# Three of each group's four row gathers wait for a later event, in both stages of a graph network

## What was changed

`gather_groups` gets a list of three pairs, one for each of the columns 1 to 3, of a semaphore and a number of groups. Before each of these gathers GpSimd waits until that semaphore has counted the group that frees the slot, moved by that number; the counts are constants, since the gathers are written out. The first column waits as before. In the first stage the three events are the update of the node sums of group g-10, the masks of group g-6 and the hidden layer of group g-7; in the second they are the turned weights of g-7, the sum of both sides of g-4 and the logits of g-5.

```diff
-def gather_groups(pool, k, r, table, s_freed):
+def gather_groups(pool, k, r, table, s_freed, paces):
 
     for g in range(k.groups):
         u = g % U
         rows = -(-(k.E - g * EG) // J) if g == k.E // EG else P
         after(pool, s_freed, g + 1 - U)
         for j in range(J):
+            if j:
+                s_pace, later = paces[j - 1]
+                after(pool, s_pace, g + 1 - U + later)
             pool.indirect_dma_start(out=r.got[u][0:rows, j, :], out_offset=None, in_=table,
                                     in_offset=bass.IndirectOffsetOnAxis(ap=k.src_t[0:rows, g, j:j + 1], axis=0)
                                     ).then_inc(r.s_got[u], 16)
...
-            gather_groups(pool, k, r, k.tab_a, s["m_sum"])
+            gather_groups(pool, k, r, k.tab_a, s["m_sum"], [(s["m_agg"], -2), (s["m_masks"], 2), (s["m_hp"], 1)])
...
-            gather_groups(pool, k, r, k.tab_l, s["t_ndp"])
+            gather_groups(pool, k, r, k.tab_l, s["t_ndp"], [(s["t_turned"], 1), (s["t_zp"], 4), (s["t_ep"], 3)])
```

## The program it belongs to

```python
def _L0_gnn_ref(x, edge_index, edge_attr, ...):            # message passing
    msg_in = jnp.concatenate([x[src], x[dst], edge_attr], axis=-1)
    h = jax.nn.relu(msg_in @ msg_W1 + msg_b1)
    messages = h @ msg_W2 + msg_b2
    aggregated = jax.ops.segment_sum(messages, dst, num_segments=x.shape[0])
    u = jax.nn.relu(jnp.concatenate([x, aggregated], axis=-1) @ upd_W1 + upd_b1)
    return _layer_norm(x + (u @ upd_W2 + upd_b2), ln_gamma, ln_beta)

def _L1_gnn_ref(x, edge_index, W_l, b_l, W_r, b_r, att, bias):   # attention, 4 heads of 32
    x_l = (x @ W_l.T + b_l).reshape(n, H, C)
    x_r = (x @ W_r.T + b_r).reshape(n, H, C)
    z = jax.nn.leaky_relu(x_l[src] + x_r[dst], NEG_SLOPE)
    e = jnp.einsum('ehc,hc->eh', z, att)
    e = jnp.exp(e - jax.ops.segment_max(e, dst, num_segments=n)[dst])
    alpha = e / (jax.ops.segment_sum(e, dst, num_segments=n)[dst] + 1e-16)
    out = jax.ops.segment_sum(alpha[:, :, None] * x_l[src], dst, num_segments=n)
    return jax.nn.elu(out.reshape(n, H * C) + bias)
```

## The kernel as it stood

| | |
|---|---|
| median of three runs | 5346.38 us (5329.44 to 5369.25) |
| profiled execution, its own time | 5360.47 us |
| its span in the trace | 5358.7 us |
| busy: TensorE / VectorE / ScalarE / GpSimd | 3655.8 / 2064.4 / 1805.1 / 2981.3 us |
| gathers of the first stage, L840 | 1,564, busy 1483.8 us, idle before them 1294.7 us |
| gathers of the second stage, L840 | 1,564, busy 1477.9 us, idle before them 1016.2 us |
| TensorE's granted clock, 300 to 2700 us and 2950 to 5250 us | 0.66 and 0.73 of full |
| DMA share in the same two stretches | 0.35 and 0.26 |

### One profiled run, no edit

The page is one execution under the profiler, slowest core; times in us unless marked ns, Lnnn a source line. Parts: engine busy times, 40 slices in busy tenths (PEclk is TensorE's granted clock), DMA queues, the critical chain, the costliest instruction groups (busy, mean ns, idle before and its releaser), DMA issues.

```text
span 5358.7 us, 115591 instructions
## 1 busy us (share of the span) xinstructions
PE 3655.8 (68%) x30835; PEld 2596.1 (48%) x30835; DVE 2064.4 (39%) x7747; ACT 1805.1 (34%) x4374; POOL 2981.3 (56%) x3167
## 2 busy tenths in 40 slices
PE   4766766666666666666665777777777777777776
PEld 3555555555555555555554444444444444444443
DVE  3233332233232323233333444444444444444445
ACT  3222222222222222222222444444444444444444
POOL 4655555455555555555553666665666666666664
PEclk6666666666666666666666777777777777767777
DMA  5333333333333333333332222222222222222221
GB/s 139 112 101 101 102 98 99 94 102 101 96 101 98 99 98 97 97 102 98 101 103 56 68 69 69 67 69 68 68 69 67 69 68 68 69 67 69 68 68 50
DMA packets 397851, 456.11 MB, mean 85 GB/s; under 512 B 156421, under 2 KB 296931, under 8 KB 397759
## 3 DMA queue, kind: packets, MB, share of 16 engines
q1 hardware_dynamic: 297263, 249.90, 16.6%
q0 software_dynamic: 100096, 205.00, 14.4%
q10 hardware_dynamic: 400, 0.20, 0.0%
HBM read 434.70 MB, written 20.07 MB: 85 GB/s over the span
## 4 chain that ended last, share of the span: by engine, by line
PE 41%; issue 23%; another core or an unknown queue 22%; DVE 6%; ACT 4%; DVEq 3%; DMA 1%; SPq 0%; ACTq 0%; POOL 0%; POOLq 0%
PE bank L1452 8%; PE bank L2186 7%; PE bank L2179 4%; PE bank L2167 3%; PE bank L1443 3%; PE bank L2196 2%; PE bank L2199 2%; PE bank L2177 2%; PE bank L1454 2%; PE bank L1462 2%; PE bank L1469 2%; ACT t_a_row L2235 2%; PE bank L1471 1%; DVEq L1549 1%
## 5 line engine op out<-in xcount | busy, mean ns | idle before, releaser
L840 POOL DMA_INDIRECT m_ring<-tab_a,src_t x1564 | 1483.8, 949 | 1294.7 <-DVE m_pre L1545 850.8
L840 POOL DMA_INDIRECT t_ring<-tab_l,src_t x1564 | 1477.9, 945 | 1016.2 <-remote 557.9
L1452 PE MATMUL bank<-w,m_attr_t 128*128 128x128 f32 x3128 | 850.0, 406 | 55.3 <-DVE m_hot L1535 39.6
L1452 PEld LDWEIGHTS bank<-w,m_attr_t 128*128 128x128 f32 x3128 | 730.4, 287 | 131.7 <-issue 77.0
L2186 PE MATMUL bank<-t_zt,att_wn 128*128 128x512 f32 x782 | 643.1, 919 | 47.6 <-DVE t_zt L2295 41.9
L2223 ACT ACTIVATE t_a_edge<-bank 128x512 f32<-128x512 f32 x391 | 233.6, 597 | 1260.9 <-remote 913.0
L1462 PE MATMUL bank<-m_hid,m_hot 128*32 128x129 f32 x3128 | 219.6, 364 | 593.3 <-DVE acc L1554 383.0
L2179 PE MATMUL bank<-ident,t_ring 128*128 128x128 f32 x1564 | 451.2, 350 | 241.6 <-issue 240.5
L2177 PE MATMUL bank<-t_hot_t,t_win 96*128 96x128 bf16 x1564 | 388.5, 259 | 285.5 <-issue 272.1
L1554 DVE TENSOR_TENSOR acc<-acc,bank 128x64 f32 x391 | 86.7, 222 | 1227.8 <-remote 1108.2
L1502 ACT ACTIVATE m_hid<-m_pre 128x512 f32<-128x512 f32 x391 | 246.6, 631 | 726.1 <-DVE m_pre L1545 493.1
(11 more groups left out here) (253 smaller groups left out, 5902.9 us busy)
## 6 DMA issues: line engine op xcount, KB each, us to landing
m_ring<-in_edge_attr_dram SPq DMA_DIRECT2D x390, 256.0 KB
m_row<-dst_rows SPq DMA_DIRECT2D x391, 128.0 KB
t_row<-dst_rows SPq DMA_DIRECT2D x391, 128.0 KB
m_ring<-tab_a,src_t POOLq DMA_INDIRECT x1564
t_ring<-tab_l,src_t POOLq DMA_INDIRECT x1564
m_win<-tab_b SPq DMA_DIRECT2D x391, 24.0 KB
t_win<-tab_r SPq DMA_DIRECT2D x391, 24.0 KB
tab_b<-n_b SPq DMA_DIRECT2D x47, 96.0 KB
```

The lines of the kernel that those rows point to most:

```text
L840: pool.indirect_dma_start(out=r.got[u][0:rows, j, :], out_offset=None, in_=table, in_offset=bass.IndirectOffsetOnAxis(ap=k.src_t[0:rows, g ...
L1452: pe.matmul(p_hid[q % 2][:, e], lhsT=attr_t[q % 2][:, e], rhs=k.w1[:, 2, :], start=True, stop=False)
```

## Timing with the edit

Faster: a run takes 6.1% less time than it did.

| | before | after |
|---|---|---|
| median | 5349.01 us (5329.44 to 5369.25, 10 runs) | 5022.57 us (5017.63 to 5029.49, 9 runs) |
| span of the profiled execution | 5358.7 us | 5022.3 us |
| first stage, first to last start of a gather | 62.8 to 2830.8 us | 61.7 to 2502.3 us |
| second stage, first to last start of a gather | 2878.0 to 5324.9 us | 2548.8 to 4988.4 us |
| granted TensorE clock, the two long stretches | 0.66 and 0.73 | 0.69 and 0.74 |

The ratio is 0.9388, with a 95% interval of 0.9371 to 0.9405: 6.1% faster. The first stage gave 328.5 us of it (2768.0 against 2440.6 us of gathers, and the start 1.1 us earlier). The second stage takes what it took: 2446.9 us before, 2439.6 us after.

A forecast was written before the change was run, and what follows sets the result against it. The prediction named no binding engine and held the gathers and GpSimd to be off the path. Added waits off the path and nothing removed summed to 0 to a few microseconds, hence 5342 us, range 5290 to 5390 us.

The forecast's parts named there:

- the gathers are not what either stage waits for: Both stages: gathers are issued several groups early, and the only wait put down to them is 4.1 us, by TensorE.
- the gather issue is not the rate either: GpSimd, both stages: four gathers take about 5.0 us, while a second-stage group takes 6.2 us and a first-stage group more.
- slack in which GpSimd can catch up: GpSimd's idle time, 1.5 us of every 6.2 us in the second stage, was to make up for gathers moved later.
- The sum: Whole kernel: 2,346 waits added on GpSimd, off the path, nothing removed; 0 to a few microseconds on the path.
- the new waits bind in the first stage: First stage, where the chain is slow: the second gather moves by about 3 us, the two behind it as much or more.
- its three conditions are met when GpSimd reaches them: Second stage: the three new waits are mostly met already, so the gathers stay about where they are.
- the rival on the slower side: Late fourth gathers delay next groups, TensorE and VectorE wait: 0.2 us for 782 groups, 156 us, 5502 us; slower by over 1%: 0.14.
- Spreading the gathers: Edge loads and stores: spread-out gathers might leave them freer, a small possible gain; no row showed such a loss.

## Afterwards

### Why the prediction was wrong

It forecast 5342 us and no change. Measured was a ratio of 0.9388 (0.9371 to 0.9405), 5022.57 us against 5349.01 us.

**The main cause.** The gathers set the pace of both stages: with the first stage's gathers left out from the third round on, and one of four in the second, the kernel took 3575.5 us and not 5391.78 us, with TensorE's granted clock at 0.94 and 0.86 in the two stages and not at 0.66 and 0.73. In the first stage each run of gathers used to be let go by VectorE's addition `m_sum`, which itself waits for TensorE's hidden layer `m_hp`; GpSimd sat idle 3.67 us on average at 219 waits in 340 groups. With the new wait of the fourth gather alone, one gather is kept back and goes on directly at `m_hp`, while VectorE still adds: 340 waits of 1.61 us, and a group falls from 7.19 to 6.32 us. That one wait alone gave a ratio of 0.9425 (0.9405 to 0.9446). The same wait put on `m_sum` gave 1.000 (0.9978 to 1.0023), so it is the event and not the keeping back. The waits of the second and third gather of the first stage, without the fourth's, gave 0.9672 (0.965 to 0.9693), so the gains do not add up.

**The step that failed: "the gathers are not what either stage waits for".** It rested on the list of who waited for the gathers, 4.1 us in all. That list holds only instructions that wait on a gather's own semaphore, and it is still 4.1 us after the change. The gathers hold up the stages in another way, which that list cannot show: the counts of TensorE's matmuls, which GpSimd and the others wait for, follow the run of gathers. In the second stage the semaphore of the weighted sums was counted a median 2.22 us after the start of the run's last gather, and with three gathers in place of four a median 2.16 us after the start of the third, so that the whole group became shorter.

**The step "the gather issue is not the rate either".** Four gathers take 5.0 us of a group's 6.2 us, and the rest (GpSimd's wait of 1.5 us) was read as slack in which GpSimd can catch up. It is no slack: leaving out one gather of four shortened a second-stage group by 1.40 us on the same chip, which is more than the 1.25 us of a gather and its gap. The sum that fits is run of gathers + time until TensorE's count + release. For a second-stage group by rows of the trace before that is 3.74 us from the first to the fourth start, 2.2 us to the count and 0.3 us to the next start, together 6.2 us, the whole time of the group.

**The sum.** The prediction saw that the new waits bind in the first stage and move gathers there, and it put the value of that at zero to a few microseconds, since GpSimd was held to be off the path. It was 328.5 us.

**What was right.** The second stage does not change: 2446.9 us of gathers before, 2439.6 us after, since its three conditions are met when GpSimd reaches them: the four gathers of a group still start 0.30 us behind each other. The gathers are not slowed or sped up themselves (945 ns each, before and after). And the rival on the slower side, late gathers that make engines wait, did not show: the wait for gathers stayed at 4.1 us.

**Two other readings.** Spreading the gathers is not the cause: with the fourth gather's wait alone, which gave 5.75 of the 6.1%, 339 of 340 runs still have four gathers 0.30 us behind each other. The Trainium skill, in "GPSIMD Engine Reference", section Key points, says that GpSimd shares its SBUF interfaces with VectorE and that instructions with two SBUF inputs or in a two-port mode contend with it. The addition `m_pre` took 691 ns with the gathers and 691 ns without them, so by that instruction nothing was lost to contention; it reads one of its inputs from PSUM, and so is not of the kind named, and no run here shows that contention.

The Trainium skill, in "DMA: Bandwidth & Descriptors", section "Anatomy of one DMA — SWDGE (gpsimd) path", puts a DMA issued by GpSimd at about 2.0 us and its bytes by 436 GB/s; for a gather of 64 KB that is an estimate of 2.15 us. The trace agrees: 2.17 and 2.20 us at the median in the two stages, from the start on GpSimd to the last completion packet.

**What stays open.** Why TensorE's counts follow the gathers. The landing of the last gather, a median 2.13 us after its start, is not what they wait for: with three gathers 213 of 303 counts came before its last packet had ended. Whether the issue on GpSimd or the transfers hold TensorE up was not tried. The sum of run, count and release did not forecast two runs: 0.9672 where only the second and third gather wait, and 0.9581 where the first waits for `m_hp` and the other three follow at once; the number and length of GpSimd's waits go with their times, but nothing more was shown.

### What to carry to other kernels

An engine with idle time whose results nobody is seen to wait for can still set the pace. Look whether its idle time always ends in the same way and whether the period of the loop is the sum of its work, a fixed latency and a release; if so, leave a part of its work out once and measure. Then the event that lets it go on is worth choosing: keep a part of the work back for an earlier event of the chain, here one gather of four for TensorE's count, so that it fills the time until the VectorE instruction behind it is done. The same part kept back for the later event won nothing here.

### What the runs showed of the hardware

That the semaphores of matmuls that read no gathered row of the run in flight are counted a nearly fixed time after that run's last gather starts was not expected: 2.22 us with four gathers (middle 80%: 2.15 to 2.41 us) and 2.16 us with three, partly before that gather had landed. Nor was the size of it: without gathers a first-stage group took 3.7 us and not 7.2 us in the middle of the stage, with the granted clock at 0.94 and not at 0.66.

A recorded matmul's end can lie well before its semaphore's count. In the first stage after the change the hidden layer (`m_hp`) was counted a median 3.3 us after the latest recorded end of its matmuls, and in the second the logits (`t_ep`) 0.01 us after; so TensorE's "issue" gaps and busy share told little of what bound these stages.
